# A graph network on one core: max passes with six buffers of 8 columns in place of four of 12

**Trace summary.** The page is one execution under the profiler, slowest core; times in us unless marked ns, Lnnn a source line. Parts: engine busy times, 40 slices in busy tenths (PEclk is TensorE's granted clock), DMA queues, the critical chain, the costliest instruction groups (busy, mean ns, idle before and its releaser), DMA issues. The chain is left out here.

```text
span 10435.5 us, 243710 instructions
## 1 busy us (share of the span) xinstructions
PE 8813.9 (84%) x61627; PEld 5912.6 (57%) x61627; DVE 6918.6 (66%) x15581; ACT 2022.0 (19%) x3256; POOL 6575.9 (63%) x6345
## 2 busy tenths in 40 slices
PE   4999999998788888888888885888888888888882
PEld 4999999997444444544444443444444444444441
DVE  7999999997755565565565564555555555565554
ACT  5777777776200000000000002000000000000000
POOL 3333333331577777777777777777777777777776
PEclk9999999999899999999999995989898889999896
DMA  1000000001233333333333332333333333333332
GB/s 39 12 13 12 12 13 13 12 13 44 80 100 102 100 101 101 100 99 101 100 101 99 102 100 75 99 96 99 95 95 97 95 97 95 96 97 97 95 98 78
DMA packets 536959, 801.11 MB, mean 77 GB/s; under 512 B 233087, under 2 KB 365125, under 8 KB 536326
## 3 DMA queue, kind: packets, MB, share of 16 engines
q0 software_dynamic: 201920, 313.12, 15.1%
q10 hardware_dynamic: 91808, 310.46, 7.7%
q1 hardware_dynamic: 242850, 174.21, 6.3%
HBM read 470.75 MB, written 327.92 MB: 77 GB/s over the span
## 5 line engine op out<-in xcount | busy, mean ns | idle before, releaser
L710 POOL DMA_INDIRECT lower<-table,idx x5736 | 5502.1, 959 | 2123.2 <-issue 1741.1
L1063 PE MATMUL psum<-arena,work 125*128 125x384 bf16 x19200 | 3504.5, 349 | 778.9 <-DVE work L1358 778.9
L1063 PEld LDWEIGHTS psum<-arena,work 125*128 125x128 bf16 x19200 | 1975.8, 104 | 2380.5 <-DVE work L1358 908.6
L1388 DVE TENSOR_TENSOR lower<-lower,psum 128x384 f32<-128x384 f32 x1564 | 770.5, 547 | 2697.1 <-issue 1267.1
L1396 DVE SCALAR_TENSOR_TENSOR lower<-lower,mask 128x96 f32<-128x96 f32 x5728 | 1836.8, 321 | 204.2
L1044 PE MATMUL psum<-We,lower 128*128 128x384 f32 x3124 | 1204.7, 533 | 408.7 <-DVE lower L1388 399.5
L809 ACT ACTIVATE mask<-same 128x12 f32 (+1 forms) x522 | 71.5, 206 | 7302.0 <-issue 3707.9
L699 POOL DMA_INDIRECT sums_dram<-total,sidx x123 | 302.1, 2456 | 1459.6 <-ACT total L801 1445.3
L1258 DVE TENSOR_TENSOR lower<-ramp_p,arena 128x4096 bf16<-128x4096 bf16 x492 | 1126.1, 2289 | 62.4 <-PE psum L959 41.5
L1044 PEld LDWEIGHTS psum<-We,lower 128*128 128x128 f32 x3124 | 628.2, 207 | 822.5 <-DVE lower L1388 374.7
L959 PE MATMUL psum<-lower 128*128 128x100 bf16 x15744 | 1053.3, 208 | 9.8 <-DVE lower L1258 8.8
(11 more groups left out here) (222 smaller groups left out, 4733.0 us busy)
## 6 DMA issues: line engine op xcount, KB each, us to landing
states<-lower ACTq DMA_DIRECT2D x520, 576.0 KB
lower<-table SPq DMA_DIRECT2D x8320, 0.4 KB
lower<-table ACTq DMA_DIRECT2D x8320, 0.4 KB
lower<-in_ea_main SPq DMA_DIRECT2D x520, 192.0 KB
lower<-table,idx POOLq DMA_INDIRECT x5736
srcbc<-in_src_pe SPq DMA_DIRECT2D x384, 62.5 KB
XA<-in_x SPq DMA_DIRECT2D x10, 840.0 KB
idx<-in_src SPq DMA_DIRECT2D x520, 6.0 KB
```

The source lines that it names most:

```text
L710: pool.indirect_dma_start(out=gbuf[b][:, n, :], out_offset=None, in_=table[:, :], in_offset=bass.IndirectOffsetOnAxis(ap=idx[b][:, n:n + 1 ...
L1063: last = nc.tensor.matmul(to, one_hot[e][j][:, r, :], of, start=g == 0 and m == 0, stop=g == PG - 1 and m == 2)
L1388: tt(rows, rows, bank[b % 2 * QG + q][:, 0:n * D], ALU.add).then_inc(s_qadd[k], 1)
```

**Timings so far.**

- median of three runs: 10440.64 us (10437.68 to 10440.69)
- the profiled execution's own time: 10437.26 us
- its span: 10435.5 us
- granted clock of TensorE: 0.916 of full speed
- busy: PE, DVE, ACT, POOL: 84%, 66%, 19%, 63%
- gathers of GpSimd (line 710): 5736, 5502.1 us busy, 2123.2 us idle ahead of them
- DMA, mean over the span: 77 GB/s

**Reference program.**

```python
def _egnn_conv(x, src, dst, edge_attr, W_msg, W_edge, W_root, b):
    msg = x[src] @ W_msg + edge_attr @ W_edge
    agg = jax.ops.segment_max(msg, dst, num_segments=x.shape[0])
    agg = jnp.where(jnp.isneginf(agg), 0.0, agg)
    return agg + x @ W_root + b

edge_index = jnp.stack([src, dst])
h = jnp.maximum(_layernorm(x, axis=-1), 0.0)
x = x + _L0_gnn_ref(h, edge_index, ...)          # mean over the edges, two products, batch norm, relu
h = jnp.maximum(_layernorm(x, axis=-1), 0.0)
c1 = jax.nn.leaky_relu(_egnn_conv(h, src, dst, edge_attr, W1_msg, W1_edge, W1_root, b1))
c2 = jax.nn.leaky_relu(_egnn_conv(c1, src, dst, edge_attr, W2_msg, W2_edge, W2_root, b2))
return x + c2
```

**Change tried.** The same 48 columns a round are cut into six parts of 8, each with a buffer. TensorE's three columns are the last ones of parts 0, 2 and 4, each accumulated in a PSUM bank of its own (three banks in place of two), and their one-hots are made three parts ahead in place of two. The single rows belong to part 5. They are issued in four groups of 16 on each of the two engines, in place of eight groups of 8. SyncE issues a group after the loads of each of parts 0 to 3 (before: three, three and two groups after those of parts 0 to 2); ScalarE issues a group before the store of each of parts 1 to 4 (before: three, three and two groups before the stores of parts 0 to 2).

```diff
--- before.py
+++ after.py
@@ -32,8 +32,9 @@
 GCOLS = GT * NP
 GBODY = 4
 GLOOPS = GROUPS // GBODY
-U = 12
-PARTS = 4
+U = 8
+PARTS = 6
+LEAD = 3
 CLOOPS = EP // (PARTS * U)
 LASTU = EP - PARTS * U * CLOOPS
 QG = U // 4
@@ -54,10 +55,11 @@
 LASTCOL = EP - LASTU
 ROWU = U - 1
 ROWB = PARTS - 1
-ROWH = (3, 3, 2)
-RH = 8
-RN = 8
-PESET = (0, 1, 2)
+ROWH = (1, 1, 1, 1, 0)
+ROWA = (0, 1, 1, 1, 1, 0)
+RH = 4
+RN = 16
+PESET = (0, 2, 4)
 PM = 4
 PG = TILES // PM
 TB = 5
@@ -256,7 +258,7 @@
         bank = [psum[:, n * 512:(n + 1) * 512] for n in range(8)]
         pairs_ps = [psum[:, k * 1024:(k + 1) * 1024] for k in range(2)]
         sum_ps = [bank[4 + k][:, 0:HV] for k in range(2)]
-        acc = [bank[6 + b] for b in range(2)]
+        acc = [bank[5 + n] for n in range(len(PESET))]
         turn_ps = bank[6][:, 0:P]
         total_ps = bank[7][:, 0:SW]
         HIST = bank[0][0:VB, 0:P]
@@ -445,7 +447,7 @@
 
         def ahead(i, b):
 
-            return (i, b + 2) if b + 2 < PARTS else (i + 1, b + 2 - PARTS)
+            return (i, b + LEAD) if b + LEAD < PARTS else (i + 1, b + LEAD - PARTS)
 
         def pool_columns(i, b, u):
 
@@ -537,7 +539,7 @@
             def load_edges(k, c, i, b, u):
 
                 if not (isinstance(c, int) and c < PARTS):
-                    sp.wait_ge(s_q[k], (c - 2) * QG)
+                    sp.wait_ge(s_q[k], (c - (PARTS - 2)) * QG)
                 if u == U:
                     sp.dma_start(ea_q[b], ea_main[bass.ds(c, 1)].rearrange("a k q p -> (a k) q p")) \
                         .then_inc(s_ea[b], 16)
@@ -843,9 +845,8 @@
                     act.wait_ge(s_wrote[ROWB], CHUNKS16[ROWB] * (k - 1) + i * 16)
                     act.sem_inc(s_go, 1)
                     for b in range(PARTS):
-                        if b < ROWB:
-                            fetch_rows(act, mybir.EngineType.Activation, P // 2, s_rowA,
-                                       range(sum(ROWH[0:b]), sum(ROWH[0:b + 1])))
+                        fetch_rows(act, mybir.EngineType.Activation, P // 2, s_rowA,
+                                   range(sum(ROWA[0:b]), sum(ROWA[0:b + 1])))
                         store_states(k, i * PARTS + b, b, U, i * (PARTS * U) + b * U)
                 rounds(act, one_round)
                 stage_mask(k, 0, LASTU, LASTCOL)
@@ -1052,7 +1053,7 @@
                 if pe_columns(i, b):
                     at = columns_before(k, i, b)
                     e = column_of(b) % 2
-                    to = acc[e][:, 0:PM * D]
+                    to = acc[column_of(b)][:, 0:PM * D]
                     pe.wait_ge(s_low, LB * (k + 1))
                     for j in range(NB):
                         pe.wait_ge(s_poh, at * NB + (j + 1))
@@ -1366,7 +1367,7 @@
                 if pe_columns(i, b):
                     at = columns_before(k, i, b)
                     dve.wait_ge(s_pmm, at + 1)
-                    tt(picked[:, :, :], acc[column_of(b) % 2][:, 0:PM * D].rearrange("p (m d) -> p m d", m=PM),
+                    tt(picked[:, :, :], acc[column_of(b)][:, 0:PM * D].rearrange("p (m d) -> p m d", m=PM),
                        pick[:, bass.ds(i * PCOLS + column_of(b), 1), :].rearrange("p a m -> p (a m)").unsqueeze(2)
                        .to_broadcast([P, PM, D]), ALU.mult).then_inc(s_pput, 1)
                     dve.wait_ge(s_pput, at * 3 + 1)
```

**Predicted.** GpSimd's gathers were taken to bound the max passes, with a floor of 55.4 us a round; the first pass gains nothing, the second 170 us of its 173 us of waits, leaving 10270 us, range 10220 to 10400.

**Effect.** Run time went down by 1.3%.

| | before | after |
|---|---|---|
| median | 10439.16 us (4 runs) | 10300.89 us (4 runs, 10295.26 to 10304.72) |
| ratio | | 0.9866, 95% interval 0.9854 to 0.9878 |
| span of the profiled run | 10435.5 us | 10293.5 us |

What follows compares the result with a forecast made beforehand.

Steps and rivals of the forecast that it cites:

- 55.4 us a round: GpSimd's floor in the max passes: 44 gathers a round at 1.26 us each; the second pass was expected close to it.
- Those waits come from a loop of the 128 single rows: Second pass: SyncE issues its 64 rows, VectorE does the last part, its buffer is stored, then next rows; GpSimd waits 173 us.
- the room for a gain: Second pass: 65 rounds x 3.0 us are 195 us, the gain bounded by 173 us of waits and taken as 170 us.
- The store ahead of the rows: ScalarE puts 24 rows ahead of the first part's store, holding back GpSimd's next gather; the change stores that part first.
- The more numerous loads: Two extra index and edge loads on SyncE, some 2.8 us each between row groups; rival case 10600 us, slower 0.10.
- the shorter last part: End of each round: the last part loses four steps, about 1.4 us, and its store gets shorter by a third.

**Why the time was forecast nearly right, for a reason that was only a small part.**

**The main cause of the gain is where SyncE's code lies.** SyncE issues the loads of a round in a loop. In the kernel before, the second max pass fetches instructions in every round (281 packets of queue 14 between 6700 and 10000 us, 2 in the first pass), and SyncE's branch back to the start of its loop takes 4.14 us in place of 0.92 us. The change altered the number of SyncE's instructions, ahead of the loop and in it, and the fetches fell from 355 to 44. With 32 idle instructions of SyncE ahead of the second pass and nothing else changed, the old kernel took 10276.46 us in place of 10438.63 us. With 114 of them in the changed kernel it took 10463.45 us in place of 10300.89 us. Either way it is 162 us. The rest of the change costs 24 us, with the fetches or without, which leaves the 138 us that were measured.

**The number: met by luck.** It was forecast at 10270 us (10220 to 10400), and 10300.89 us was measured. But what the change was made for, the buffers, the stores and the rows, costs 24 us in sum; the gain comes from code that came to lie well by chance. The same change with its code moved by 114 instructions took 10463.45 us, which is 63 us above the range and slower than the kernel before. The first pass was said to gain nothing, and made 792 gathers in 1000 us against 794. The second was said to come close to 55.4 us a round, and came to 56.1 us from 58.4 us.

**"Those waits come from a loop of the 128 single rows": the step that failed.** In the second pass GpSimd waited 173 us in total for buffers to be stored, and this was put down to a loop: rows issued one by one, the last part of the round, its store, the next rows. The loop is real: VectorE does wait for the rows, 21.6 us in the round of the earlier trace rows. But the first pass runs the same loop with the same buffers, and there GpSimd waited 0.3 us for stores. That the two passes differ by 3.0 us a round was taken as the room for a gain, and it was never asked what makes two equal passes unequal. The answer was the fetches: with them gone and nothing else changed, four buffers of 12 made 789 gathers in 1000 us of the second pass and 791 in the first, and the waits for stores had vanished.

**The store ahead of the rows: a small part.** It was said that the 24 single rows that ScalarE issues ahead of the first part's store hold the next gather back. With that order alone changed in the old kernel the waits for stores went from 173 us to 0.3 us, but the waits for indices went from 12.5 to 141 us, and the kernel took 10405.73 us in place of 10438.63 us: 33 us of gain. A wait is put down to what ended last, and the fetches stayed. Whether that order gains anything without the fetches was not measured.

**The more numerous loads and the rows by 16: mis-sized.** The two more loads of indices and edges a round were priced as a risk that would bring 10600 us if the single rows stayed the loop. The 2.8 us that the prediction gives for each was an estimate: between two row groups the kernel before shows 2.2 us (8529.42 to 8531.65), and the changed one 2.7 us (8508.18 to 8510.87). With six buffers and the rows still issued 8 at a time, with no fetches, the kernel took 10482.24 us and both passes stood at 57.3 us a round. So that risk was real: all of the change but the rows by 16 costs 206 us over the old kernel with its code moved (10276.46 us). The prediction gave no price to the rows by 16, and these gave 181 us back; from the load of the edges to the last of 16 rows SyncE took 8.34 us with one group and 8.87 us with two of 8. How the 24 us that are left divide between the order of the stores, the places of TensorE's columns, the number of parts and the rows was not separated, and nor was what the shorter last part gives. The traces show only where they stand: between an execution of the old kernel with its code moved and one of the changed kernel, 16.5 us apart, 4 us are in the gathers of the second pass and 11 us in the wait for the last store behind them (17.8 us against 7.0 us).

**How the code comes in: only in part shown.** The traces show a branch back that takes 3.2 us more (4.14 against 0.92 us), with about five packets of instructions a round, of 2.90 MB / 355 = 8.2 KB each. They don't show what makes a loop be fetched anew. Moving it by 128 instructions left fetches and time as they were (355 packets, 10438.43 us), where moving it by 32 took them away (44 packets, 10276.46 us). From these two shifts a step of 128 instructions or less is an estimate, and not proved.

**What to carry to other kernels.**

When two stretches of a kernel do the same work at a different pace, find out what differs before you explain either: here one line of the table of DMA queues (355 packets of instructions, 281 of them in one pass) held a gain of 162 us that 32 idle instructions bring. Instructions added to SyncE's program ahead of its loop took the fetches away (32 of them, 355 packets to 44) or brought them back (114 in the changed kernel, 44 to 355), so compare the instruction queue before and after each edit, and judge the edit between kernels that both don't fetch. A wait in the profile names what came last, not what was late: when one of 173 us goes and another of 141 us takes its place, look for a cause ahead of both.

**What the runs showed of the hardware.**

- A loop of SyncE was fetched anew in each round or not at all, and moving it was enough to change that: 355 packets of instructions became 44 when 32 idle instructions were put ahead of it in the kernel before, and 44 became 355 with 114 in the changed one. Each time it was 162 us for the 65 rounds of one pass, 2.5 us a round.
- About five packets of 8.2 KB came in each round (281 between 6700 and 10000 us).
- Moving the loop by 128 instructions left the fetches (355 packets, 10438.43 us), moving it by 32 took them away (44 packets, 10276.46 us), and taking instructions out of the loop and ahead of it, in the kernel moved by 32, brought them back (354 packets, 10343.41 us). That fits a place that counts modulo 128 instructions or a divisor of it, an estimate from these shifts; other steps were not tried.
- In the rounds shown, the branch back of SyncE took 4.14 us with the fetches in the kernel before, 3.82 us in the changed one and 6.83 us with four buffers and the rows by 16, from issue to issue; without them it took 0.92 to 0.94 us. The kernel with the rows by 16 had 2 packets between 2800 and 6200 us, in its first pass, and still took 2.07 us there (median of 54 rounds). So a fetched loop had no single price here.
- From the load of the edges to the last of 16 single rows SyncE took 8.34 us with one group and 8.87 us with two.
